# Slot lookup by one-hot products inside the routed stage of a mixture-of-experts kernel

## The edit

`slots_phase` is gone, and `routed_phase` looks its slots up itself. All lines of the table are loaded into SBUF in 16 plain loads, with 80 blocks on the partitions, and a column with the block's first row number is added. The ends are loaded twice, transposed, once shifted by one block. For each expert VectorE makes a one-hot matrix, 80 blocks by 625 slots, that has a 1 where the slot falls in the block; TensorE multiplies it with the lines, 125 slots at a time; ScalarE copies the product, and VectorE searches it for row number and score. The token and score columns are used in place, without copies by expert. The loops are written out in full and no longer run as a hardware loop. In a turn GpSimd gathers for one expert and then scatters for the expert three lower. The gathered rows have three buffers and each result tile two; the turned rows and the products have two PSUM banks each, with two more for the looked-up lines. In the diff, the weights, copies and units steps that only change how their indices are written are left out.

```diff
--- before.py
+++ after.py
@@ -1374,177 +1374,120 @@
                 eng.tensor_scalar(scan[:, :], scan[:, :], before[:, :], None, ALU.add).then_inc(s["rank"], 1)
-def slots_phase(core, table, ends, token, score):
+def routed_phase(core, cst, rows_in, w1, b1, w2, b2, table, ends, routed):
     nc = core.nc
...
-def routed_phase(core, cst, rows_in, w1, b1, w2, b2, token, score, routed):
...
-    R = 2
+    R = 3
     K = HID + 1
+    WIDE = 2 * BLOCK + 1
     HALF = SL * TPE // 2 + 2 - SL * TPE // 2 % 2
...
+    names = ("w0 w1 whi wlo tab0 tab ends io base first hot look line cnt tok T hi lo hm act gh gl one O ev swg0 swg1 swg2 sws")
     with core.phase("routed", names) as (s, sbuf, psum):
...
+        def ring(n, shape, dt=F32, ways=2):
+            return [sbuf(f"{n}{q}", shape, dt) for q in range(ways)]
+        lines = sbuf("lines", [NB, EXPERTS, WIDE])
+        end, begin = sbuf("end", [NB, EXPERTS]), sbuf("begin", [NB, EXPERTS])
+        base = sbuf("base", [NB, EXPERTS])
+        order = sbuf("order", [NB, CAP])
+        r0, r1 = sbuf("r0", [SL, TPE]), sbuf("r1", [SL, TPE])
+        past, hot = ring("past", [NB, CAP]), ring("hot", [NB, CAP])
+        junk, found, line = ring("junk", [SL, 2, BLOCK]), ring("found", [SL, 1]), ring("line", [SL, WIDE])
+        token, score = sbuf("token", [SL, ST], U32), sbuf("score", [SL, ST])
         w1r, w1h, w1l = ring("w1r", [P, KC, HID]), ring("w1h", [P, KC, HID], F32R), ring("w1l", [P, KC, HID], F32R)
         w2r, w2h, w2l = ring("w2r", [K, D]), ring("w2h", [K, D], F32R), ring("w2l", [K, D], F32R)
         b1r = ring("b1r", [HID, 1])
...
+        x = ring("x", [SL, TPE, D], ways=R)
         xh, xl = ring("xh", [P, KC, 2 * HALF], F32R), ring("xl", [P, KC, 2 * HALF], F32R)
         act = sbuf("act", [K, 2, HALF])
         gh, gl = sbuf("gh", [K, 2, HALF], F32R), sbuf("gl", [K, 2, HALF], F32R)
         zero = sbuf("zero", [P, KC, 2 * HALF - SL * TPE])
-        res = [sbuf(f"res{i}", [SL, D]) for i in range(TPE)]
-        T = [psum(f"T{j}", [P, KC, P]) for j in range(3)]
+        res = [ring(f"res{i}_", [SL, D]) for i in range(TPE)]
+        T = [psum(f"T{j}", [P, KC, P]) for j in range(2)]
+        L = [psum(f"L{j}", [SL, 512]) for j in range(2)]
         Hp = psum("Hp", [HID, 2, 512])
-        O = [psum(f"O{j}", [SL, D]) for j in range(3)]
...
+        O = [psum(f"O{j}", [SL, D]) for j in range(2)]
+        ga, wt = [s[f"swg{i}"] for i in range(R)], [s["w0"], s["w1"]]
         gh_f, gl_f = (v.ap().rearrange("a b n -> a (b n)") for v in (gh, gl))
...
+        span = range(TPE)
+        LAND = 16 * TPE
         with nc.Block() as block:
             @block.sync
             def _(eng):
...
+                eng.dma_start(end[:, :], ends.rearrange("(e b) -> b e", b=NB), allow_slow_non_contiguous=True).then_inc(s["ends"], 16)
+                eng.wait_ge(s["first"], 1)
+                eng.dma_start(begin[1:NB, :], ends.rearrange("(e b) -> b e", b=NB)[0:NB - 1, :], allow_slow_non_contiguous=True).then_inc(s["ends"], 16)
+                for e in range(EXPERTS):
+                    eng.dma_start(lines[:, e, 0:2 * BLOCK], table[e * NB:(e + 1) * NB, :]).then_inc(s["tab" if e else "tab0"], 16)
+                for e in range(EXPERTS):
+                    q = e % 2
+                    wait(eng, s["wlo"], (e - 1) * 2)
+                    wait(eng, s["act"], e - 1)
+                    eng.dma_start(w1r[q][:, :, :], chunked(w1[e])).then_inc(wt[q], 16)
+                    eng.dma_start(w2r[q][0:HID, :], w2[e]).then_inc(wt[q], 16)
+                    eng.dma_start(w2r[q][HID:K, :], b2[e].unsqueeze(0)).then_inc(wt[q], 16)
+                    eng.dma_start(b1r[q][:, :], b1[e].unsqueeze(1)).then_inc(wt[q], 16)
             @block.gpsimd
             def _(eng):
...
-                run(eng, (3, scatter), (0, gather))
...
+                eng.iota(order[:, :], [[1, CAP]], base=0, channel_multiplier=0, allow_small_or_imprecise_dtypes=True)
+                eng.iota(base[:, :], [[0, EXPERTS]], base=0, channel_multiplier=BLOCK, allow_small_or_imprecise_dtypes=True)
+                eng.iota(r0[:, :], [[SL, TPE]], base=0, channel_multiplier=1, allow_small_or_imprecise_dtypes=True)
+                eng.iota(r1[:, :], [[SL, TPE]], base=1, channel_multiplier=1, allow_small_or_imprecise_dtypes=True).then_inc(s["io"], 1)
+                def gather(e):
+                    eng.wait_ge(s["tok"], (e + 1) * TPE)
+                    wait(eng, s["T"], (e - R + 1) * TPE)
+                    for i in span:
+                        n = e * TPE + i
+                        eng.indirect_dma_start(x[e % R][:, i, :], None, rows_in,
+                                               bass.IndirectOffsetOnAxis(ap=token[:, n:n + 1], axis=0)).then_inc(ga[e % R], 16)
+                def scatter(e):
+                    wait(eng, s["sws"], e * LAND)
+                    for i in span:
+                        n = e * TPE + i
+                        eng.wait_ge(s["ev"], n + 1)
+                        eng.indirect_dma_start(routed, bass.IndirectOffsetOnAxis(ap=token[:, n:n + 1], axis=0), res[i][e % 2][:, :], None,
+                                               compute_op=ALU.add).then_inc(s["sws"], 16)
+                static_pipeline([(1, gather), (4, scatter)], EXPERTS)
+                eng.wait_ge(s["sws"], EXPERTS * LAND)
             @block.tensor
             def _(eng):
...
+                def look(e):
+                    if e == 1:
+                        eng.wait_ge(s["tab"], 16 * (EXPERTS - 1))
+                    eng.wait_ge(s["hot"], 2 * e + 2)
+                    for i in span:
                         n = e * TPE + i
...
+                        wait(eng, s["line"], n - 1)
+                        eng.matmul(L[n % 2][:, 0:WIDE], hot[e % 2][:, i * SL:(i + 1) * SL], lines[:, e, :], start=True, stop=True).then_inc(s["look"], 1)
+                def turn_and_down(r):
+                    e, f = r - 2, r - 3
+                    for i in span:
+                        if 0 <= e < EXPERTS:
+                            n = e * TPE + i
+                            eng.wait_ge(ga[e % R], (e // R + 1) * LAND)
+                            wait(eng, s["lo"], n - 1)
+                            for c in range(KC):
+                                m = eng.transpose(T[n % 2][:, c, 0:SL], x[e % R][:, i, c * P:(c + 1) * P], cst.ident[0:SL, 0:SL])
+                            m.then_inc(s["T"], 1)
+                        if 0 <= f < EXPERTS:
+                            n, q = f * TPE + i, f % 2
+                            eng.wait_ge(s["gl"], f + 1)
+                            wait(eng, s["ev"], n - 1)
+                            cols = slice(i * SL, (i + 1) * SL)
+                            three(eng, O[n % 2][:, :], gh_f[:, cols], gl_f[:, cols], w2h[q][:, :], w2l[q][:, :], True, True).then_inc(s["O"], 1)
+                def up(e):
+                    q = e % 2
                     eng.wait_ge(s["lo"], (e + 1) * TPE)
                     eng.wait_ge(s["wlo"], (e + 1) * 2)
                     wait(eng, s["act"], e)
@@ -1554,82 +1497,116 @@
                             m = three(eng, Hp[:, b, 0:HALF], w1h[q][:, c, :], w1l[q][:, c, :], xh[q][:, c, cols], xl[q][:, c, cols],
                                       c == 0, c == KC - 1)
                     m.then_inc(s["hm"], 1)
...
+                eng.wait_ge(s["tab0"], 16)
+                eng.wait_ge(s["base"], 1)
                 eng.wait_ge(s["one"], 2)
-                run(eng, *tiles((1, turn_slots), (2, down)), (1, up))
+                for r in range(EXPERTS + 3):
+                    if r < EXPERTS:
+                        look(r)
+                    turn_and_down(r)
+                    if 0 <= r - 2 < EXPERTS:
+                        up(r - 2)
             @block.scalar
             def _(eng):
...
+                def copy_lines(e):
+                    for i in span:
+                        n = e * TPE + i
+                        eng.wait_ge(s["look"], n + 1)
+                        wait(eng, s["tok"], n - 1)
+                        eng.activation(line[n % 2][:, :], L[n % 2][:, 0:WIDE], ACT.Copy).then_inc(s["line"], 1)
...
+                static_pipeline([(0, copy_lines), (2, high), (2, acts), (1, weights)], EXPERTS)
             @block.vector
             def _(eng):
...
+                def place(e):
+                    q = e % 2
+                    wait(eng, s["look"], (e - 1) * TPE)
+                    eng.tensor_scalar(past[q][:, :], order[:, :], begin[:, e:e + 1], None, ALU.is_ge).then_inc(s["hot"], 1)
+                    eng.wait_ge(s["hot"], 2 * e + 1)
+                    eng.scalar_tensor_tensor(hot[q][:, :], order[:, :], end[:, e:e + 1], past[q][:, :], ALU.is_lt, ALU.mult).then_inc(s["hot"], 1)
+                def find(e):
+                    for i in span:
+                        n = e * TPE + i
+                        own = line[n % 2]
+                        eng.wait_ge(s["line"], n + 1)
```

(177 more changed lines are left out.)

## The computation

```python
probs = jax.nn.softmax(logits, axis=-1)
flat_probs = probs.transpose(2, 0, 1).reshape(En, T)      # 16 x 10000
scores, tok_idx = jax.lax.top_k(flat_probs, cap)          # cap = 625
toks = xf[tok_idx]
h = jax.nn.gelu(jnp.einsum('ecd,edh->ech', toks, w1) + b1[:, None, :])   # 512 -> 64
y = jnp.einsum('ech,ehd->ecd', h, w2) + b2[:, None, :]                   # 64 -> 512
y = y * scores[..., None]
routed = jnp.zeros_like(xf).at[tok_idx.reshape(-1)].add(y.reshape(-1, Dn))
shared = jax.nn.gelu(xf @ sw1 + sb1) @ sw2 + sb2
out = (routed + shared).reshape(Bn, Sn, Dn)
```

## The kernel as it stood

| What | us |
| --- | --- |
| median of three runs | 5509.27 |
| profiled execution, its own time | 5506.21 |
| its span | 5504.4 |
| PE busy | 4216.8 (77%) |
| DVE busy | 2992.2 (54%) |
| ACT busy | 2139.4 (39%) |
| GpSimd (POOL) busy | 1455.9 (26%) |
| HBM read and written | 597.24 MB and 322.46 MB |

### Profiler output for the unedited kernel

The page is one execution under the profiler, slowest core; times in us unless marked ns, Lnnn a source line. Parts: engine busy times, 40 slices in busy tenths (PEclk is TensorE's granted clock), DMA queues, the critical chain, the costliest instruction groups (busy, mean ns, idle before and its releaser), DMA issues. The chain is left out here.

```text
span 5504.4 us, 70253 instructions
## 1 busy us (share of the span) xinstructions
PE 4216.8 (77%) x22571; PEld 3378.6 (61%) x22571; DVE 2992.2 (54%) x6700; ACT 2139.4 (39%) x3450; POOL 1455.9 (26%) x1380
## 2 busy tenths in 40 slices
PE   5766989799897710663389897989889897989533
PEld 2334868688786610542179773988579774988311
DVE  3435754377685564434755445554455435554588
ACT  0111213222337800220133564347533664347566
POOL 1322112211340007774433004310233004310243
PEclk9887999899998855665589995999789995999755
DMA  8994237722896603666955226532555127532354
GB/s 235 295 273 152 77 114 250 238 72 71 330 401 244 235 20 90 121 127 157 330 177 162 76 94 231 162 112 91 194 171 162 72 96 234 162 106 92 136 195 161
DMA packets 493679, 924.32 MB, mean 168 GB/s; under 512 B 107759, under 2 KB 108039, under 8 KB 492632
## 3 DMA queue, kind: packets, MB, share of 16 engines
q1 hardware_dynamic: 296076, 532.11, 29.2%
q0 software_dynamic: 118272, 237.34, 15.8%
q10 hardware_dynamic: 79088, 151.77, 7.6%
HBM read 597.24 MB, written 322.46 MB: 167 GB/s over the span
## 5 line engine op out<-in xcount | busy, mean ns | idle before, releaser
L684 PE MATMUL hidden_O<-hidden_xh,w_hi 128*128 128x256 f32 (+1 forms) x2560 | 728.8, 285 | 0.3 <-DVE hidden_xl L1057 0.2
L685 PE MATMUL hidden_O<-hidden_xh,w_lo 128*128 128x256 f32 (+1 forms) x2560 | 717.0, 280 | 0.0
L686 PE MATMUL hidden_O<-hidden_xl,w_hi 128*128 128x256 f32 (+1 forms) x2560 | 716.8, 280 | 0.0
L684 PE MATMUL output_O<-w_hi,output_hh 128*128 128x512 f32 (+1 forms) x1264 | 503.3, 398 | 56.5 <-DVE output_hl L1950 56.5
L1829 POOL DMA_INDIRECT hidden_agg<-edge_sums,edge_where x316 | 339.6, 1075 | 756.8 <-DVE hidden_xin L1876 605.6
L1860 ACT ACTIVATE hT<-hidden_O,hidden_b 128x256 f32<-128x256 f32 (+1 forms) x640 | 247.6, 469 | 659.1 <-PE hidden_O L686 659.1
L685 PE MATMUL output_O<-w_hi,output_hl 128*128 128x512 f32 (+1 forms) x1264 | 502.4, 397 | 0.0
L686 PE MATMUL output_O<-w_lo,output_hh 128*128 128x512 f32 (+1 forms) x1264 | 502.1, 397 | 0.0
L684 PEld LDWEIGHTS hidden_O<-hidden_xh,w_hi 128*128 128x128 f32 x2560 | 484.4, 189 | 1.5 <-DVE hidden_xl L1057 1.4
L685 PEld LDWEIGHTS hidden_O<-hidden_xh,w_lo 128*128 128x128 f32 x2560 | 485.2, 190 | 0.0
L686 PEld LDWEIGHTS hidden_O<-hidden_xl,w_hi 128*128 128x128 f32 x2560 | 483.3, 189 | 0.0
(11 more groups left out here) (376 smaller groups left out, 10014.4 us busy)
## 6 DMA issues: line engine op xcount, KB each, us to landing
hidden_xin<-g SPq DMA_DIRECT2D x156, 512.0 KB, 4.0
g<-output_y SPq DMA_DIRECT2D x156, 512.0 KB, 2.7
order_basis<-in_L_gnn_basis SPq DMA_DIRECT2D x128, 480.0 KB, 16.5
edge_sums<-message_res SPq DMA_DIRECT2D x160, 256.0 KB
edge_sums<-relation_res SPq DMA_DIRECT2D x80, 256.0 KB, 2.0
order_x<-in_x SPq DMA_DIRECT2D x39, 512.0 KB, 17.9
normed<-order_y ACTq DMA_DIRECT2D x39, 512.0 KB, 9.2
root_xin<-normed SPq DMA_DIRECT2D x39, 512.0 KB, 3.7
```

Source lines behind the costliest of these rows:

```text
L684: eng.matmul(out, a_hi, b_hi, start=start, stop=False)
L685: eng.matmul(out, a_lo, b_hi, start=False, stop=False)
L686: return eng.matmul(out, a_hi, b_lo, start=False, stop=stop)
```

## Timing with the edit

Faster: a run takes 2.4% less time than it did.

The changed kernel takes 5382.28 us (median of four runs, 5370.95 to 5387.56), the kernel before 5512.67 us over its four runs; the medians lie 130 us apart. The ratio is 0.9756, with a 95% interval of 0.9734 to 0.9778, so the change saves 2.44%, 134 us of the time before. The profiled spans are 5368.8 us after and 5504.4 us before.

The account below looks back on a forecast made before the run. The prediction took GpSimd to bound both the fetch stage and the routed stage. From 5509.3 us it took 119 us for the fetches and 36 us for shorter turns, giving 5354, predicted as 5355 us, range 5325 to 5395.

Parts of the forecast that it names:

- The lead-in: Lookup work left before the first row gather: estimated 30 us, 20 to 60 possible, against 149.1 us before; saves 119 us.
- The step that failed: Routed stage, per expert: double result buffers end the landing wait, so about 22.5 us falls to 20.5 us.
- the last turns: End of the routed stage, turns without searches: expected to fall a little more; together with the other turns 36 us.
- what bounds the old turn: Routed stage before the change: GpSimd, with five gathers and five scatters per expert making 19.3 us of 23.7 us.
- second result buffers: Routed stage: with double result buffers, VectorE's wait for the previous expert's scatters to land goes.
- TensorE's and VectorE's added work would hide: Lookup under the routed turns: VectorE's work about 15 us, under GpSimd's 19.3; with waits its turn 20 to 22 us.
- The way to a slower kernel: Routed turns run serially at low TensorE clock: 31 us each, 136 us lost against 119 saved, 5526 us; slower 0.03.

## Review

### Why the prediction was right in its range and direction, and wrong in its sum

The main cause of the measured 134 us is that the stage of 80 indirect fetches is gone, and that its work fits into time in which TensorE and VectorE stood idle (in a turn of the kernel before, from 2270.0 to 2293.3 us, TensorE was busy 14.4 and VectorE 8.6 of 23.3 us). From the start of the lookup to the first row gather the profile shows 149.1 us before and 17.1 us after; from the first row gather to the last scatter 378.6 and 378.3 us. Both halves of that are needed: with the same lookups by products run in a row ahead of the turns the kernel took 5449.3 us, by the ratios to the kernel before, which was run beside each, 79 us more than with the lookups inside them, and kept only 1.0% of the 2.4%. A lookup by itself takes 7.1 us (the first three start at 2039.3, 2046.4 and 2053.5 us), 114 us for 16 in a row. With all of them in a row TensorE began to turn gathered rows 122.2 us after the start of the lookup. In the kernel before, with the fetches, that took 155.3 us, from 2032.20 us to this instruction:

```profile
2187.45 1.07 PE L1543 MATMUL routed_T<-cst_ident,routed_x 125*128 125x125 f32 x4 [164.90 <-DMA routed_x<-normed,routed_ix]
```

So products in place of the stage of fetches are worth 33 us by themselves, and hiding them in the turns is what pays most. What the third buffer of gathered rows, the loops written out in full and the smaller number of PSUM banks did was not run alone.

Point by point:

- The lead-in, expected at 30 us (a saving of 119): it was 17.1 us (a saving of 132). This term was mis-sized by 13 us. The two transposed loads of 4-byte pieces, which were part of it, were issued in 0.34 and 0.49 us, and the first one-hot pass began 9.5 us after the stage's start, 8.4 us of that a wait for them to land. The one-hot passes and the five products and searches of the first expert, of which the prediction named one each, took the other 7.6 us.
- The step that failed is the turn, expected to fall from about 22.5 to 20.5 us and, with the last turns, to give 36 us. The whole routed stretch gave 0.3 us: the full turns fell from 22.57 to 22.21 us, the last three from 22.0 to 20.2 us, and the first scatter came 42.5 us after the first gather instead of 33.4, because three more lookups and the first products now stand between. I added up VectorE's work and let it wait for the first-layer products, but did not add up TensorE: 10.6 us for turned rows and second-layer products, 5 to 6 for the first layer and 6.05 for the lookup, much of it at the lower of its two clock levels. The products of the first layer show the levels side by side: their starts lie 0.79 us apart for each group of three at 2222.9 to 2225.3 us and 0.43 us apart at 2225.8 to 2226.7 us; the granted clock there is 0.50 and then 1.00 of the full speed, which is 1.2 and 2.4 GHz. Over a turn it was 0.66 or 0.58.
- The prediction also took GpSimd for what bounds the old turn. Its ten indirect DMAs make 19.3 us there, and the old turn was 22.57 us; what set it was not tested in the kernel before.
- A second limit was missed beside TensorE's. Each expert's scatters wait until those of the expert before have landed, 7 to 13 us after their issue. I took the second result buffers to end that wait, but they end only VectorE's part of it. With the two low parts of the second product left out, some 4.2 us of TensorE's work per turn (ten products of 0.42 us), and all else equal, the kernel took 5377.9 us and the turn stayed at 22.05 us, now with 26.6 us of landing waits on GpSimd. With the landing wait loosened alone, by scattering odd experts to another tensor, which leaves half of the routed sum out of the result, the turn stayed at 22.21 us. With both, it fell to 19.36 us and the kernel took 5328.3 us, by the ratios 56 us less than the changed kernel. So neither of the two alone gave more than 0.2 us of the 2 us by which the turn was expected to fall.
- That TensorE's and VectorE's added work would hide was right but for 0.9 us (with the lookups taken out of the turns the turn was 21.32 and not 22.21 us), and the second result buffers are part of the reason: with one buffer each, the turn went to 24.72 us and the kernel to 5405.2 us, by the ratios 30 us more.
- The order of gathers and scatters on GpSimd, which the sum left out, was rightly left out: put back alone it gave 5370.7 us and a ratio of 0.9757 to the kernel before, against 0.9756.
- The way to a slower kernel, a turn of 31 us with everything in a row at the low clock, did not come about. TensorE was low in clock, as feared, but the turned rows and products overlap VectorE and ScalarE, and a turn with a lookup was 22.2 us.

The errors had opposite signs, 13 us more saved at the lead-in and 36 us less in the turns, and so 5382 us lies within 5325 to 5395, 27 us above the forecast. That they partly cancelled was luck: with the lead-in at its expected 30 us and the turns as measured, the time would have been about 5395 us, an estimate from 5382 and the 13 us, at the very edge of the range.

The wait behind the landing limit is one the kernel needs, since two experts can pick the same row. The Trainium skill says in "DMA: Bandwidth & Descriptors", section "Rules for kernel authors", that an accumulating DMA reads its destination and writes it later with nothing held in between, so that one should "Wait for the earlier DMA's semaphore". No run here tried to leave it out on the same rows; the price of it is shown, 8.7, 8.6 and 9.3 us of waiting on GpSimd in the last three turns.

### What to carry to other kernels

When a stage of small indirect DMAs can be written as one-hot products, look at whether a neighbouring stage has idle TensorE and VectorE time, since the gain is in the overlap: the same products ahead of the loop kept 1.0% and inside it 2.4%. Sum every engine's work in the new turn, not only the one that bounds the old, and take TensorE at the clock that its rows show. Before paying for a shorter turn, list all waits that close within a microsecond of each other: here two near 22 us hid one another, and removing either alone measured as nothing.

### What the runs showed of the hardware that was not expected

- The landing of an indirect DMA lies far behind its issue in these turns, in which the DMA engines were busy 0.68 to 0.73 of the time. The accumulating scatters occupied GpSimd for 2.0 us each and landed 9.7 us after issue at the median, 12.6 at most; the gathers took 1.2 and landed after 5.4. The Trainium skill says in "Perfetto Trace Analysis", section "DMA Instruction — SWDGE (GPSIMD)", that such an instruction's end in the profile is the end of descriptor generation and not of the data movement; the trace agrees with it, with 2.0 against 9.7 us.
- 16 plain loads of the table, 80 lines of 1000 bytes each, were issued in 14.7 us and landed 2.0 us after issue, while 80 indirect fetches of 125 such lines cost 1.52 us each on GpSimd, 122 us in all.
- Turns of equal work alternated between 21.7 and 22.7 us, with 18.6 and 20.5 us of busy TensorE and a granted clock of 0.66 and 0.58. What sets the alternation was not tested.
